# Context attention in a fused block: score units in twelve slots instead of sixteen, turned weights in nineteen instead of sixteen

## What was changed

The 16 score units of a batch take slots 0, 0, 1, 2, 3, 3, 4, 5, 6, 6, 7, 8, 9, 9, 10, 11. The exponentials begin at slot 14 instead of 17. The turns begin at slot 15 instead of 18 and take 0, 1, 2, 3, 5, 6, 7, 8, 10, 11, 12, 13, 15, 16, 17, 18 from there, so that the last turn stays in slot 33. The copies, products and reloads follow their units, and the row maxima come two slots after the last unit that they need. The starting positions of the batches stay.

```diff
--- before.py
+++ after.py
@@ -85,7 +85,9 @@
 CTX_CHUNKS = SK // 512
 CTX_UNITS = T * CTX_CHUNKS
 CTX_P = [47, 56, 65, 74]
-CTX_TURN = CTX_UNITS + 2
+CTX_SCORED = [3 * n // 4 for n in range(CTX_UNITS)]
+CTX_EXP = CTX_SCORED[-1] + 3
+CTX_TURNED = [CTX_EXP + 1 + 5 * n // 4 for n in range(CTX_UNITS)]
 CHUNKS_HELD = 3
 DUE = {
     "ao": [(19, 1), (35, 1), (49, 1), (65, 2)], "out": [(19, 3), (35, 3), (49, 3), (66, 3)],
@@ -130,12 +132,13 @@
     return due(name, p, slot - 1) if slot else due(name, p - 1, CROSS_PER - 1)
 
 
-def ctx_unit(p, slot, first=0):
-    for b in range(B):
-        i = CROSS_PER * (p - CTX_P[b]) + slot - first
-        if 0 <= i < CTX_UNITS:
-            return b, i % T, i // T
-    return None
+def ctx_units(places, p, slot, later=0):
+    return [(b, n % T, n // T) for b in range(B) for n in range(CTX_UNITS) if CROSS_PER * (p - CTX_P[b]) + slot - later == places[n]]
+
+
+def ctx_most(p, turn):
+    return [(b, turn % T, m) for b in range(B) for m in range(CTX_CHUNKS // 2)
+            if CROSS_PER * (p - CTX_P[b]) + turn // 2 == CTX_SCORED[4 * m + 3] + 2]
 
 
 def pass_start(i):
@@ -783,14 +786,11 @@
                             cross_products(m - 1)
                     elif cross_it(p, slot - 1) == CROSS_ITS - 1 or (slot == 0 and cross_it(p - 1, CROSS_PER - 1) == CROSS_ITS - 1):
                         cross_products(CROSS_ITS - 1)
-                    unit = ctx_unit(p, slot)
-                    if unit is not None:
+                    for unit in ctx_units(CTX_SCORED, p, slot):
                         ctx_scores(*unit)
-                    unit = ctx_unit(p, slot, CTX_TURN)
-                    if unit is not None:
+                    for unit in ctx_units(CTX_TURNED, p, slot):
                         ctx_turn(*unit)
-                    unit = ctx_unit(p, slot, CTX_TURN + 1)
-                    if unit is not None:
+                    for unit in ctx_units(CTX_TURNED, p, slot, 1):
                         ctx_products(*unit)
                     h, d = (p + LEAD) // H, (p + LEAD) % H
                     ending = 0 <= h < B and p + LEAD >= 0
@@ -1016,13 +1016,12 @@
                 sp.dma_start(w3[:, c], a["w3"][:, c * P:(c + 1) * P, :].rearrange("x p n -> p x n")).then_inc(ffn_loaded, 16)
             for p in range(CTX_P[0], LAST_P):
                 for slot in range(CROSS_PER):
-                    for b in range(B):
-                        i = CROSS_PER * (p - CTX_P[b]) + slot - T
-                        if i % T == 0 and 0 <= i < CTX_UNITS and b * CTX_CHUNKS + i // T + CHUNKS_HELD < B * CTX_CHUNKS:
-                            load_keys(b * CTX_CHUNKS + i // T + CHUNKS_HELD)
-                        i -= CTX_TURN + 1
-                        if i % T == 0 and 0 <= i < CTX_UNITS and b * CTX_CHUNKS + i // T + CHUNKS_HELD < B * CTX_CHUNKS:
-                            load_values(b * CTX_CHUNKS + i // T + CHUNKS_HELD)
+                    for b, half, m in ctx_units(CTX_SCORED, p, slot, 1):
+                        if half == T - 1 and b * CTX_CHUNKS + m + CHUNKS_HELD < B * CTX_CHUNKS:
+                            load_keys(b * CTX_CHUNKS + m + CHUNKS_HELD)
+                    for b, half, w in ctx_units(CTX_TURNED, p, slot, 2):
+                        if half == T - 1 and b * CTX_CHUNKS + w + CHUNKS_HELD < B * CTX_CHUNKS:
+                            load_values(b * CTX_CHUNKS + w + CHUNKS_HELD)
                     if slot == 3:
                         for i in passes(-3, p):
                             sp.wait_ge(misc_taken, misc["xd", i] + 1)
@@ -1441,14 +1440,12 @@
                 ending = 0 <= h < B and p + LEAD >= 0
                 for slot in range(CROSS_PER):
                     m = cross_it(p, slot)
-                    unit = ctx_unit(p, slot, 1)
-                    if unit is not None:
+                    for unit in ctx_units(CTX_SCORED, p, slot, 1):
                         ctx_copy(*unit)
-                    unit = ctx_unit(p, slot, CTX_TURN + 1)
-                    if unit is not None:
+                    for unit in ctx_units(CTX_TURNED, p, slot, 1):
                         ctx_pT(*unit)
                     for b in range(B):
-                        n = CROSS_PER * (p - CTX_P[b]) + slot - CTX_UNITS - 1
+                        n = CROSS_PER * (p - CTX_P[b]) + slot - CTX_EXP
                         if 0 <= n < CTX_CHUNKS // 2:
                             ctx_exp(b, n)
                     if m is not None:
@@ -1762,15 +1759,11 @@
                         ssm_norms(b)
                 if turn == 2 and 0 <= p - FIRST_P - 1 < B * MASK_PIECES:
                     check_mask(p - FIRST_P - 1)
-                if turn in (1, 3):
-                    for b in range(B):
-                        if 0 < p - CTX_P[b] < CTX_CHUNKS // 2:
-                            ctx_max(b, turn // 2, p - CTX_P[b] - 1)
+                for b, half, m in ctx_most(p, turn):
+                    ctx_max(b, half, m)
+                    if half == T - 1 and m == CTX_CHUNKS // 2 - 1:
+                        ctx_top(b)
                 for b in range(B):
-                    if turn == 0 and p == CTX_P[b] + 4:
-                        ctx_max(b, 0, 3)
-                        ctx_max(b, 1, 3)
-                        ctx_top(b)
                     if turn == 6 and p == CTX_P[b] + 8:
                         ctx_divide(b)
                     n = 4 * (p - SSM_P[b] - 12) + turn // 2 - 2
```

## What the kernel has to compute

```python
x = x + _L0_xattn_ref(ctx, ctx, _layernorm(x), mask, ...)  # 16 heads over 4096 keys
x = x + _L0_attn_ref(_layernorm(x), ...)                   # 16 heads, softmax of the top 64 of 256
x = x + _L0_ffn_ref(_layernorm(x), Wg, We, be)             # 8 experts with a capacity
x = x + _L1_xattn_ref(_layernorm(x), ctx, w_q, w_k, w_v)   # context attention, one head
x = x + _L1_attn_ref(_layernorm(x), ...)                   # state space model, both directions
x = x + _L1_ffn_ref(_layernorm(x), tile_sigs, W, b)        # one of 8 tiles a row

def _L1_xattn_ref(x1, x2, w_q, w_k, w_v):
    q = jnp.einsum('bsi,oi->bso', x1, w_q)
    k = jnp.einsum('bti,oi->bto', x2, w_k)
    v = jnp.einsum('bti,oi->bto', x2, w_v)
    scores = jnp.einsum('bsd,btd->bst', q, k) / SCALE      # 256 x 4096 a batch, SCALE 16
    attn = jax.nn.softmax(scores, axis=-1)
    return jnp.einsum('bst,btd->bsd', attn, v)
```

## Where the time went without the edit

| | |
|---|---|
| median of 3 runs | 1686.46 us (1682.52 to 1695.34) |
| the profiled execution | 1679.21 us, span 1676.9 us |
| TensorE matmul, busy | 1386.0 us, 83% |
| TensorE weight load, busy | 854.5 us, 51% |
| VectorE busy | 1328.9 us, 79% |
| ScalarE busy | 983.3 us, 59% |
| GpSimd busy | 277.3 us, 17% |
| DMA | 132.46 MB, mean 79 GB/s |

### Its profile

How to read it: one execution, slowest core, us unless ns; L and a number is a source line. 1 busy time by engine, 2 the same in 40 slices (tenths; PEclk the granted TensorE clock), 3 DMA queues, 4 the chain that set the end, 5 groups by cost and what they waited for, 6 DMA issues and landing times. The chain is left out here.

```text
span 1676.9 us, 31531 instructions
## 1 busy us (share of the span) xinstructions
PE 1386.0 (83%) x11746; PEld 854.5 (51%) x11746; DVE 1328.9 (79%) x3956; ACT 983.3 (59%) x1589; POOL 277.3 (17%) x248
## 2 busy tenths in 40 slices
PE   3999999998999998999968897688758787754646
PEld 2555566665665655666645584365336335522213
DVE  4111169999799997989989999988978885898993
ACT  2788777777677875777733533365565445525420
POOL 5000012222122222222221322210100100010000
PEclk9999999999999999999969699788979899785667
DMA  8655423443022220220014122125526324323220
GB/s 164 124 115 140 98 50 79 90 91 64 12 42 52 52 27 27 52 51 15 27 35 151 35 87 63 51 76 165 135 74 189 108 74 129 92 71 107 79 61 6
DMA packets 96729, 132.46 MB, mean 79 GB/s; under 512 B 20640, under 2 KB 80936, under 8 KB 93488
## 3 DMA queue, kind: packets, MB, share of 16 engines
q1 hardware_dynamic: 96560, 130.26, 31.8%
HBM read 124.70 MB, written 5.51 MB: 78 GB/s over the span
## 5 line engine op out<-in xcount | busy, mean ns | idle before, releaser
L1271 ACT ACTIVATE attn_arena<-ps 128x1024 f32<-128x1024 f32 x512 | 496.5, 1023 | 188.9 <-PE ps L404 187.6
L1828 DVE MATCH_REPLACE8 attn_late<-attn_top,attn_late 128x256 f32<-128x256 f32 x1024 | 410.9, 408 | 0.0
L1825 DVE MAX8 attn_top<-attn_late 128x8 f32<-128x256 f32 x1024 | 380.7, 413 | 18.6 <-ACT attn_late L1293 18.6
L404 PE MATMUL ps<-attn_arena 32*128 32x256 f32 x4096 | 373.2, 404 | 6.7 <-ACT attn_arena L1271 4.4
L404 PEld LDWEIGHTS ps<-attn_arena 32*128 32x128 f32 x4096 | 253.3, 186 | 74.7 <-issue 40.5
L416 PE MATMUL ps<-attn_arena 128*32 128x256 f32 x4096 | 279.9, 389 | 4.2 <-issue 3.3
L1162 POOL TENSOR_SCALAR attn_late<-attn_late 128x512 f32<-128x512 f32 x64 | 95.7, 1495 | 598.9 <-DVE attn_late L1828 598.9
L416 PEld LDWEIGHTS ps<-attn_arena 128*32 128x32 f32 x4096 | 108.5, 110 | 137.5 <-issue 75.8
L1418 ACT ACTIVATE attn_arena<-attn_late,attn_arena 128x255 f32<-128x255 f32 x256 | 108.3, 497 | 100.6 <-DVE attn_late L1691 67.0
L643 PE MATMUL ps<-attn_arena 128*128 128x256 f32 x512 | 133.5, 407 | 29.4 <-ACT attn_arena L1373 29.4
L621 PE MATMUL ps<-attn_arena,attn_q 128*128 128x512 f32 x256 | 140.1, 679 | 6.7 <-ACT attn_arena L1359 6.7
(11 more groups left out here) (230 smaller groups left out, 1675.9 us busy)
## 6 DMA issues: line engine op xcount, KB each, us to landing
attn_arena<-ctxT SPq DMA_DIRECT2D x128, 256.0 KB, 4.8
attn_arena<-ctxV SPq DMA_DIRECT2D x16, 1024.0 KB, 13.1
attn_arena<-maskT SPq DMA_DIRECT2D x32, 512.0 KB, 4.4
attn_arena<-ctx SPq DMA_DIRECT2D x32, 512.0 KB, 4.2
attn_late<-rows SPq DMA_DIRECT2D x256, 64.0 KB, 2.3
attn_late<-wide SPq DMA_DIRECT2D x64, 128.0 KB, 2.9
attn_early<-wide SPq DMA_DIRECT2D x64, 128.0 KB, 3.5
wide<-attn_early SPq DMA_DIRECT2D x16, 256.0 KB, 2.9
```

Of the source, the lines that this page charges most:

```text
L404: mm = pe.matmul(ps[:, first + j - 2 * i, u * S:(u + 1) * S], kx[n % 2][rows, k0:k0 + P], qpad[rows, n % GROUPS, b * S:(b + 1) * S], start ...
L1271: act.activation(probs[m % 2][:, 2 * i:2 * i + 2], ps[:, first:first + 2, :], ACT.Exp, scale=1.0 / 16.0).then_inc(exp_done, 1)
L1825: dve.max(top[:, t, turn], s[:, i, t] if turn == 0 else work[:, i, t]).then_inc(picked, 1)
L1828: dve.match_replace(work[:, i, t], top[:, t, turn], s[:, i, t] if turn == 0 else work[:, i, t], LOW).then_inc(picked, 1)
```

## Expected

VectorE was taken to set the pace, losing time only behind other engines' lists. Taking 7 us, 4 us and 1 us off its waits gave 12 us: 1686.5 - 12 = 1674 us, range 1657 to 1690 us.

## Timing with the edit

New time over old: 1.0059, so slower.

The changed kernel took 1700.38 us, the median of 20 runs (1687.24 to 1705.4), beside 1687.03 us of the kernel before in 20 runs. The ratio is 1.0059, with a 95% interval of 1.0036 to 1.0081: 10 us slower (0.0059 x 1687), 6 to 14 us by the interval. The medians alone lie 13.4 us apart, inside it.

A forecast was written before the change was run, and what follows sets the result against it.

The forecast's parts named there:

- Which engine sets the pace: From about 1100 us on VectorE sets the pace (state scans, gating), losing time only where another engine's list is behind.
- Three slots sooner are worth 7 us of the 18.1 us wait: VectorE's 18.14 us wait at 1402 us, fourth batch: exponentials and turns start three slots sooner, taking 7 us off.
- 4 us off the 8.4 us for the places: VectorE's 8.4 us wait for the expert places, in the third batch: the change takes 4 us off.
- The exponentials no longer meet the logarithm: State pass, where a 5.9 us wait belongs to the logarithm: the earlier exponentials avoid it; no separate gain given.
- The doubled score slots as the way to lose: Score stages: doubled slots cost 1.72 us each, 14 us in two exposed batches; 1700 us if nothing regained; slower >1% 0.10.
- Nothing in the head selection stage: Where head selection still runs, VectorE is busy 36 to 38 of 40 us, so no gain was expected.

## Afterwards

### Why the prediction was wrong

The prediction was 1674 us, 12 us faster, in a range of 1657 to 1690 us; the kernel took 1700.38 us, 10 us slower (ratio 1.0059).

**The main cause.** Each engine works through a fixed list, and the change moved context work forward in the lists of TensorE and ScalarE, in front of steps that VectorE waits for. This cost time in the last two batches, where VectorE has state scans to do and nothing hides a late input; the stretch from the first to the last scan grew from 488.9 us to 499.8 us, 10.9 us.
- In the third batch the first exponentials now stand ahead of the Silu steps of a state pass. ScalarE waits 6.9 us for VectorE's row maximum before it can go on, then switches tables four times instead of twice, 1.28 us each. TensorE is idle 13.5 us there (before 8.7 us), and VectorE's wait for the experts' hidden row goes from 1.8 us to 7.9 us. With the third batch alone put back in its old slots, that wait is 1.6 us and the kernel's ratio to the kernel before 1.0035. With the turns put back but the exponentials left early it stays at 6.8 us; with the exponentials then two slots later, behind the Silu steps, it is 3.5 us.
- At the start of the fourth batch two more score units stand ahead of the projection of the third batch, and VectorE's wait for it goes from 1.8 us to 5.7 us. With the projection issued ahead of the units of its slot it was 3.2 us, and the kernel's ratio 1.0039.

With both last batches in the old slots the ratio was 0.9983 (0.9953 to 1.0012), so the new slots of the first two batches cost nothing that can be measured. Taken one at a time, the stretch from the first to the last scan was 488.9 us before, 494.8 us with only the score units moved (5.9 us more), 501.5 us with the row maxima and exponentials moved too (6.7 us more), and 499.8 us with the turns as well (1.7 us less). These are single executions, and differences of 2 us between them say nothing; the first two steps together are the loss.

**Which engine sets the pace.** Right: VectorE, and it loses time only where another list is behind. Its busy time didn't change.

**Three slots sooner are worth 7 us of the 18.1 us wait.** Wrong, and the step that failed. The wait fell by 1.5 us. It was 15.8 to 17.3 us in all five kernels with early exponentials in the fourth batch and 18.1 to 19.5 us in the three without, so the gain is real, but small. VectorE's gating waits for two things that stand next to each other in TensorE's list, behind turns and products of the fourth batch: the gate's projection, which ScalarE copies at 1444.55 us, and the last state sum of a pass, 0.64 us from 1444.38 us. When VectorE reached this wait, six turns and six products still stood ahead of them before, and five of each after: one pair less, where pairs came 2 to 3 us apart. The early start was lost on the way. The copies of the turned weights stand behind the logarithm in ScalarE's list as before, and TensorE stood 6.2 us for one at 1425.5 us (before, 4.8 us at 1400.2 us). The new order also puts eleven turns and ten products ahead instead of ten and nine, but that isn't what decided it: with turns and products in their old slots and the exponentials early the wait was 16.5 us.

**4 us off the 8.4 us for the places.** Mis-sized: 7.4 us were left. Even that 1 us isn't the change's for certain, as the same wait was 7.5 and 8.2 us in the two kernels with the third batch in its old slots, and the hidden row, one position earlier, took 6.1 us more. The sum had nothing for that.

**The exponentials no longer meet the logarithm.** True of the exponentials, which now end 8.8 us ahead of its table load (before, 2.2 us), but the first of them met the Silu steps in the third batch instead, which cost more. The Trainium skill, "ScalarE: Activation LUTs", section "Table sets: the hidden batching unit", says that calls should be grouped by table set. The trace agrees in kind: two switches more in that stretch, 2.6 us. The 6.9 us wait for the maximum in front of work that was ready is longer; no run separates the two.

**The doubled score slots as the way to lose.** The prediction named 14 us for the slots that hold two score units, in two exposed batches, and left them out of its sum. The mechanism was right, and it should have been in the sum, as those units stand ahead of the projection in the same slot. With the scores alone in twelve slots the stretch from the first to the last scan grew by 5.9 us, less than half of the 14 us; the whole time grew by 12.7 us, 7 to 18 us by its interval, which doesn't rule 14 us out. That the kernel landed on the 1700 us given for this case is luck in part: about half of the growth between the first and the last scan came from the early exponentials, which the prediction counted as a gain only.

**Nothing in the head selection stage.** Right as far as the times tell for the whole change: with the first two batches alone in the new slots, 0.9983.

**What stays open.** With the scores alone in twelve slots 4.4 us more came up between the first score unit and the first scan (270.0 us, before 265.6 us), though the whole change shows none there (263.6 us). Single executions don't tell whether the doubled slots cost that, so their share may be larger than 5.9 us.

### What to carry to other kernels

When each engine goes through one fixed list, moving a block forward is also moving everything behind it back. For every wait of the pacing engine, work out what will still stand ahead of its producer when the pacing engine gets there, before and after, and not how much sooner the block starts: three slots sooner left one pair of turn and product less of six here, 1.5 us and not 7 us. And don't place a step that waits for another engine in front of steps that are ready: here 6.9 us of ScalarE went to a row maximum with a Silu behind it, and with the exponentials behind the Silu steps VectorE's wait fell from 6.8 us to 3.5 us.

### What was not expected of the hardware

TensorE's clock fell while it was idle and the bill came later. It had stood 13.5 us before the first turn of the third batch; the first product after it (eight matmuls) took 3.75 us, the next 3.66 us, against 1.89 us for the same eight at full clock. Before, an idle time of 8.7 us in that place was followed by a single one of 3.65 us. Granted clock of the stretch of 40 us, before and after, then after in three pieces: ahead of the idle time, in it, and in the product of 3.75 us.

```profile
1203.00:1243.00 40.00, 21.27 (x97) 12.41 (x96) 37.23 (x44) 27.37 (x56) 0.00 (x0) 0.79 0.40 105
```
```profile
1219.00:1259.00 40.00, 19.32 (x79) 13.97 (x80) 31.25 (x39) 25.97 (x49) 0.00 (x0) 0.62 0.32 88
...
1205.00:1218.00 13.00, 12.84 (x56) 6.14 (x58) 11.91 (x16) 6.71 (x15) 0.70 (x1) 1.00 0.74 210
1218.00:1232.00 14.00, 0.53 (x9) 0.11 (x2) 13.69 (x15) 3.37 (x8) 0.00 (x0) 0.64 0.53 142
...
1243.65:1247.40 3.75, 3.75 (x9) 2.93 (x10) 3.72 (x3) 3.74 (x6) 0.00 (x0) 0.50 0.00 0
```

The first number behind that of POOL is the clock as a share of 2.4 GHz. It was 1.00 while TensorE was busy 12.84 of 13 us, 0.64 on average in the idle time, and 0.50, which is 1.2 GHz, in the slow product. So this wait of TensorE cost more than its length: 3.6 us in two products, before 1.8 us in one.

A table load in front of an activation took 1.28 us, and the Silu followed 0.01 us after it (1234.58 + 1.28, then 1235.87). The Trainium skill, "ScalarE: Activation LUTs", section "What ACT_TABLE_LOAD costs", adds about 1.38 us of drain to the load for each switch; here no such time shows: the decays ahead of the load ended at 1234.57 us, 0.01 us before it began.

Runs of one kernel differ with the granted clock: the kernel before took 1677.02 us in one run at a mean clock of 0.902 and 1698.48 us in another at 0.889, twice the effect in question. The time of single executions could not have told these kernels apart.
